# One queue for the image patches, sync for the rest in order of use, and all four embeddings ahead of the first transposes

### Which function is being tuned?

```python
def reference(x, txt, ...):                       # x (4, 3, 196, 196), txt (4, 512, 128)
    h = tok(x)                                    # 14x14 patches of 588 values @ W + b, class token, + pos: (4, 197, 128)
    h = concatenate([h, txt], axis=1)             # (4, 709, 128)
    h = h + attn(layernorm(h), ...)               # qkv, 8 heads, softmax(q k^T * scale + rel. bias), w_out, layernorm, gelu MLP, layernorm
    h = h + ffn(layernorm(h), ...)                # top-2 of 8 experts, each an LSTM over the 4 images
    return h
```

### What does the change do?

The loads are dealt out again. Scalar carries the patches of all images alone, in order; of image 0 the first two slices come first, under a semaphore of their own. Sync carries the token weights, two middle slices of image 0, the position terms, the texts and small weights, and the bias, which now stands ahead of the copies of image 0's keys. TensorE runs `embed(0)` slice by slice with its three sums in three banks, and all four embeddings before the first transposes. VectorE takes the sums of image 3 ahead of `low_dense(0)`. On GpSimd the copies of queries move behind `keep_own(2)` and `keep_own(3)`, and ScalarE runs `apply(2)` before `copy_tokens(1)`.

```diff
@@ -394,7 +394,7 @@
             "zero": ([P, PLACES], F32), "less_mean": ([P, 2, PLACES], F32), "shift": ([P, 2, PLACES], F32), **norm_tiles(PLACES),
         }, "f_")
         S = semaphores(nc, ctx, NORM_SEMS + """
-            weights_in vectors_early ident_in cols_in rows_in heads_in qkv_in
+            weights_in patches_early vectors_early ident_in cols_in rows_in heads_in qkv_in
             patches_in0 patches_in1 patches_in2 patches_in3 text_in0 text_in1 text_in2 text_in3
             bias_in0 bias_in1 bias_in2 bias_in3 bias_in4 bias_in5
             pos_ready own_text_ready tokens_psum tokens_read eps_ready less_mean_ready shift_ready normed_act kept n1_turned xT_ready
@@ -460,8 +460,10 @@
             if kind == KEYS_B:
                 engine.wait_ge(S["k_lo_ready"], b + 1)
 
-        def tokens_bank(b):
-            return ps[:, (b % 2) * BANK:(b % 2 + 1) * BANK]
+        def tokens_psum(b, t):
+
+            first = (0, 2 * BANK, 3 * BANK)[t] if b == 0 else (b % 2) * BANK + t * HID
+            return ps[:, first:first + HID]
 
         def scores_at(n):
             return ps[0:ROWS, (n % 2) * 2 * BANK:(n % 2 + 1) * 2 * BANK]
@@ -488,28 +490,34 @@
             engine.tensor_scalar(keep["att"][:, g, b, :], s["oT"][:, gi % 2, :], keep["b_v"][:, g:g + 1], None, ALU.add
                                  ).then_inc(S["att_ready"], 1)
 
-        def load_image(queue, b):
-            FULL = slice(0, PCH - 1)
-            if b > 0:
-                queue.dma_start(h0[:, b, 1:PLACES, :], d["text"][b]).then_inc(text_in[b], 16)
+        FULL, EARLY, MIDDLE = slice(0, PCH - 1), slice(0, 2), slice(2, PCH - 1)
+
+        def load_patches(queue, b):
             queue.dma_start(patches[:, b, FULL, :], d["patches"][b][:, FULL, :]).then_inc(patches_in[b], 16)
             queue.dma_start(patches[0:LAST_ROWS, b, PCH - 1, :], d["patches"][b][0:LAST_ROWS, PCH - 1, :]).then_inc(patches_in[b], 16)
-            if b == 0:
-                queue.dma_start(h0[:, b, 1:PLACES, :], d["text"][b]).then_inc(text_in[b], 16)
+
+        def load_text(queue, b):
+            queue.dma_start(h0[:, b, 1:PLACES, :], d["text"][b]).then_inc(text_in[b], 16)
 
         @block.sync
         def _(sp):
-            FULL = slice(0, PCH - 1)
             sp.dma_start(w_tok[:, FULL, :], d["tok_W"][:, FULL, :]).then_inc(S["weights_in"], 16)
-            sp.dma_start(w_tok[0:LAST_ROWS, PCH - 1, :], d["tok_W"][0:LAST_ROWS, PCH - 1, :]).then_inc(S["weights_in"], 16)
-            load_image(sp, 0)
+            sp.dma_start(patches[:, 0, MIDDLE, :], d["patches"][0][:, MIDDLE, :]).then_inc(patches_in[0], 16)
+            sp.dma_start(w_tok[0:LAST_ROWS, PCH - 1, :], d["tok_W"][0:LAST_ROWS, PCH - 1, :]).then_inc(patches_in[0], 16)
+            sp.dma_start(pos, d["pos"]).then_inc(S["vectors_early"], 16)
+            sp.dma_start(add, d["add"]).then_inc(S["vectors_early"], 16)
+            load_text(sp, 0)
             sp.dma_start(keep["ident"][:], d["ident"]).then_inc(S["ident_in"], 16)
+            load_text(sp, 1)
             sp.dma_start(s["w_qkv"][:], d["w_qkv"]).then_inc(S["qkv_in"], 16)
             sp.dma_start(s["w_q"][:], d["w_q"]).then_inc(S["qkv_in"], 16)
             sp.dma_start(keep["cols"][:], d["cols"]).then_inc(S["cols_in"], 16)
             sp.dma_start(s["head_of"][:], d["head_of"]).then_inc(S["heads_in"], 16)
-            load_image(sp, 2)
+            load_text(sp, 2)
+            load_text(sp, 3)
             sp.dma_start(keep["rows"][:], every_partition(d["rows"], ROWS_N)).then_inc(S["rows_in"], 16)
+            for i in range(RT):
+                sp.dma_start(s["bias"][:, i, :], d["bias"][:, i, :]).then_inc(bias_in[i], 16)
 
             def stack_keys(b):
 
@@ -522,8 +530,6 @@
                                      src[g * GD:(g + 1) * GD, b % 2, :].bitcast(F32)).then_inc(stacked[b % 2], 16)
 
             stack_keys(0)
-            for i in range(RT):
-                sp.dma_start(s["bias"][:, i, :], d["bias"][:, i, :]).then_inc(bias_in[i], 16)
             stack_keys(1)
             sp.dma_start(s["head_sum"][:], d["head_sum"]).then_inc(loads["closing"], 16)
             for name in ("b_v", "w_out", "w_mlp1", "w_mlp2", "router_w", "pick", "iota"):
@@ -544,10 +550,10 @@
 
         @block.scalar
         def _(act):
-            act.dma_start(pos, d["pos"]).then_inc(S["vectors_early"], 16)
-            act.dma_start(add, d["add"]).then_inc(S["vectors_early"], 16)
-            load_image(act, 1)
-            load_image(act, 3)
+            act.dma_start(patches[:, 0, EARLY, :], d["patches"][0][:, EARLY, :]).then_inc(S["patches_early"], 16)
+            act.dma_start(patches[0:LAST_ROWS, 0, PCH - 1, :], d["patches"][0][0:LAST_ROWS, PCH - 1, :]).then_inc(patches_in[0], 16)
+            for b in range(1, B):
+                load_patches(act, b)
 
             def apply(b):
 
@@ -619,9 +625,9 @@
             apply(1)
             act.wait_ge(S["cols_in"], 16)
             keep_dense(0)
+            apply(2)
             copy_tokens(1)
             copy_values(0)
-            apply(2)
             keep_dense(1)
             copy_values(1)
             apply(3)
@@ -712,17 +718,17 @@
             own_text(0)
             own_text(1)
             norm_terms(0)
+            norm_terms(1)
             own_text(2)
-            norm_terms(1)
-            own_text(3)
             keep_own(0)
             norm_terms(2)
-            spread_queries(0)
+            own_text(3)
             keep_own(1)
             norm_terms(3)
             keep_own(2)
+            spread_queries(0)
+            keep_own(3)
             spread_queries(1)
-            keep_own(3)
             prepare_closing(pool, keep, c, C)
             spread_queries(2)
 
@@ -760,11 +766,10 @@
             def sum_tokens(b):
                 dve.wait_ge(text_in[b], 16)
                 dve.wait_ge(S["tokens_psum"], b + 1)
-                bank = tokens_bank(b)
-                dve.tensor_tensor(h0[:, b, 0, :], bank[:, 0:HID], pos[:, 0, :], ALU.add)
-                dve.tensor_tensor(h0[0:IMG1, b, 1, :], bank[0:IMG1, HID:2 * HID], pos[0:IMG1, 1, :], ALU.add)
+                dve.tensor_tensor(h0[:, b, 0, :], tokens_psum(b, 0), pos[:, 0, :], ALU.add)
+                dve.tensor_tensor(h0[0:IMG1, b, 1, :], tokens_psum(b, 1)[0:IMG1, :], pos[0:IMG1, 1, :], ALU.add)
                 dve.wait_ge(S["own_text_ready"], b + 1)
-                dve.tensor_tensor(h0[0:NQ, b, OWN, :], bank[0:NQ, 2 * HID:3 * HID], h0[0:NQ, b, OWN, :], ALU.add
+                dve.tensor_tensor(h0[0:NQ, b, OWN, :], tokens_psum(b, 2)[0:NQ, :], h0[0:NQ, b, OWN, :], ALU.add
                                   ).then_inc(S["tokens_read"], 1)
                 dve.wait_ge(S["tokens_read"], b + 1)
                 norm_stats(dve, s, S, b, lambda t: h0[:, b, t, :], P, PLACES, TEXT_TILES)
@@ -837,11 +842,11 @@
             text_stats(2)
             sum_tokens(2)
             apply(1)
+            text_stats(3)
+            sum_tokens(3)
             dve.wait_ge(S["cols_in"], 16)
             low_dense(0)
             apply(2)
-            text_stats(3)
-            sum_tokens(3)
             low_dense(1)
             dve.memset(logits_at(LOGIT_BUFS - 1)[:, T:TPAD], 0.0).then_inc(S["padded"], 1)
             apply(3)
@@ -888,14 +893,28 @@
         @block.tensor
         def _(pe):
             def embed(b):
-                pe.wait_ge(patches_in[b], 32)
-                if b >= 2:
-                    pe.wait_ge(S["tokens_read"], b - 1)
-                for t, (first, m) in enumerate(((0, P), (P, IMG1), (N_IMG, NQ))):
+                tiles = tuple(enumerate(((0, P), (P, IMG1), (N_IMG, NQ))))
+
+                def part(t, k, first, m):
+                    rows = LAST_ROWS if k == PCH - 1 else PROWS
+                    return pe.matmul(tokens_psum(b, t)[0:m, :], patches[0:rows, b, k, first:first + m], w_tok[0:rows, k, :],
+                                     start=k == 0, stop=k == PCH - 1)
+
+                if b == 0:
+                    pe.wait_ge(S["weights_in"], 16)
+                    pe.wait_ge(S["patches_early"], 16)
                     for k in range(PCH):
-                        rows = LAST_ROWS if k == PCH - 1 else PROWS
-                        ins = pe.matmul(tokens_bank(b)[0:m, t * HID:(t + 1) * HID], patches[0:rows, b, k, first:first + m],
-                                        w_tok[0:rows, k, :], start=k == 0, stop=k == PCH - 1)
+                        if k == EARLY.stop:
+                            pe.wait_ge(patches_in[0], 48)
+                        for t, (first, m) in tiles:
+                            ins = part(t, k, first, m)
+                else:
+                    pe.wait_ge(patches_in[b], 32)
+                    if b >= 2:
+                        pe.wait_ge(S["tokens_read"], b - 1)
+                    for t, (first, m) in tiles:
+                        for k in range(PCH):
+                            ins = part(t, k, first, m)
                 ins.then_inc(S["tokens_psum"], 1)
 
```

(4 more changed lines are left out.)

### What does the profiler show before the change?

The page is one execution under the profiler, slowest core; times in us unless marked ns, Lnnn a source line. Parts: engine busy times, 40 slices in busy tenths (PEclk is TensorE's granted clock), DMA queues, the critical chain, the costliest instruction groups (busy, mean ns, idle before and its releaser), DMA issues. The chain is left out here.

```text
span 204.4 us, 4431 instructions; the slowest of 8 cores (198.6 to 204.4 us)
## 1 busy us (share of the span) xinstructions
PE 168.6 (83%) x1503; PEld 151.2 (74%) x1503; DVE 129.1 (63%) x443; ACT 115.6 (57%) x314; POOL 76.1 (37%) x164
## 2 busy tenths in 40 slices
PE   0059598962979989998988599988889999999993
PEld 0059496951768879896877599877778898999992
DVE  4005705989367477879667670687858979965533
ACT  0200307653657658766882379846657788767561
POOL 0101824658032107413222241674535535434322
PEclk9999759996799999999999856999969999999999
DMA  5999300689945025992000000000000000000000
GB/s 139 239 310 297 148 3 2 145 233 239 229 105 160 3 53 143 348 340 87 3 0 3 0 5 0 2 0 3 0 0 0 5 0 12 0 3 9 0 3 20
DMA packets 7128, 16.81 MB, mean 82 GB/s; under 512 B 1730, under 2 KB 3410, under 8 KB 6850
## 3 DMA queue, kind: packets, MB, share of 16 engines
q1 hardware_dynamic: 6050, 13.99, 24.6%
q10 hardware_dynamic: 1056, 2.54, 4.1%
HBM read 13.44 MB, written 0.18 MB: 67 GB/s over the span
## 5 line engine op out<-in xcount | busy, mean ns | idle before, releaser
L1190 ACT ACTIVATE e_gate<-ps,k_b 128x181 f32<-128x181 f32 (+3 forms) x120 | 39.0, 378 | 17.9 <-PE ps L1389 16.6
L1389 PE MATMUL ps<-k_n2T,k_Wi 128*128 128x90 f32 (+1 forms) x240 | 44.8, 286 | 0.0
L1389 PEld LDWEIGHTS ps<-k_n2T,k_Wi 128*128 128x128 f32 x240 | 41.3, 210 | 0.2
L1388 PE MATMUL ps<-e_start,k_Wh 128*128 128x181 f32 (+1 forms) x128 | 34.4, 352 | 2.6 <-DVE e_start L1294 2.6
L897 PE MATMUL ps<-f_w_tok,f_shared 128*128 128x128 f32 (+5 forms) x120 | 18.9, 333 | 15.1 <-DMA f_shared<-in_patches 15.1
L897 PEld LDWEIGHTS ps<-f_w_tok,f_shared 128*128 128x128 f32 (+5 forms) x120 | 18.3, 212 | 15.3 <-issue 12.5
L1249 POOL TENSOR_TENSOR e_ig<-e_gate 128x181 f32<-128x181 f32 (+2 forms) x24 | 11.3, 469 | 34.5 <-ACT e_gate L1190 34.5
L1388 PEld LDWEIGHTS ps<-e_start,k_Wh 128*128 128x128 f32 x128 | 20.2, 199 | 5.1 <-DVE e_start L1294 3.3
L650 ACT ACTIVATE f_logits<-f_logits,f_top 120x709 f32<-120x709 f32 x18 | 16.0, 887 | 13.7 <-DVE f_top L829 13.7
L986 PE MATMUL ps<-f_kS,f_q_hi 128*120 128x512 f32 (+1 forms) x48 | 18.3, 383 | 5.7 <-DVE f_top L829 5.7
L829 DVE CUSTOM_DVE_ANT_0 f_logits<-ps,f_bias 120x709 f32<-120x709 f32 x18 | 15.9, 893 | 3.6 <-issue 3.6
(11 more groups left out here) (155 smaller groups left out, 359.3 us busy)
## 6 DMA issues: line engine op xcount, KB each, us to landing
k_Wi<-in_Wi SPq DMA_DIRECT2D x1, 2048.0 KB, 10.3
k_Wh<-in_Wh SPq DMA_DIRECT2D x1, 2048.0 KB, 15.8
f_bias<-in_bias SPq DMA_DIRECT2D x6, 332.3 KB, 8.0
f_kS<-f_k_hi SPq DMA_DIRECT2D x8, 177.5 KB, 2.9
f_kS<-f_k_lo SPq DMA_DIRECT2D x8, 177.5 KB, 3.3
f_shared<-in_patches SPq DMA_DIRECT2D x2, 574.0 KB, 11.5
f_shared<-in_patches ACTq DMA_DIRECT2D x2, 574.0 KB, 12.6
k_Wh<-in_text ACTq DMA_DIRECT2D x2, 384.0 KB, 11.5
```

The source lines that it names most:

```text
L1190: act.activation(gate(u, g), gate_psum(u, g), ACT.Tanh if g == GG else ACT.Sigmoid, bias=keep["b"][:, UNITS[u][1], g:g + 1]).then_inc(S["g ...
L1388: pe.matmul(out, keep["Wh"][:, e, cols], begin(u, H), start=True, stop=False)
L1389: ins = pe.matmul(out[:, 0:x.shape[1]], keep["Wi"][:, e, cols], x, start=st == 0, stop=True)
```

### How fast was the old version?

| | |
|---|---|
| median of 3 runs | 206.32 us (205.58 to 206.34) |
| the profiled execution, its own time | 206.48 us |
| its span on the slowest core (core 3) | 204.4 us; the other cores 198.6 to 203.3 |
| granted TensorE clock, eight cores | 0.933 to 0.966 |
| busy share of the span | PE 83%, DVE 63%, ACT 57%, POOL 37% |
| moved by DMA | 16.81 MB in the whole span |

### Did it help?

New time over old: 0.9589, so faster.

The changed kernel takes 197.15 us in the median of 10 runs (195.24 to 198.73), the kernel before 205.7 us in as many runs beside it. The ratio is 0.9589 with a 95% interval of 0.9541 to 0.9637: 8.55 us faster in the medians, against the 11.1 us forecast. The spans of the cores are 191.8 to 194.9 us.

The account below looks back on a forecast made before the run. Before attention, loads and then TensorE's order were taken to bound the kernel, not work. Terms of 7.8, 3.5 and up to 3.3 us made 14.6 at most; less about 3.5, about 11 stayed: 195.2 us, range 190.5 to 201.

Parts of the forecast that it names:

- the give-back: About 3.5 us subtracted for low clock in the embeddings, text 0 landing late on sync, and keys copied behind 2 MB of bias.
- the step that was right: Ahead of the first attention step: image 1's query copy behind `keep_own(3)` no longer draws out `apply(3)`, up to 3.3 us less.
- the first transposes 7.8 us earlier: Before attention: patches on their own queue let the fourth embedding end near 22.5 us, so transposes start about 7.8 us earlier.
- 3.5 us for `embed(3)` off the path: Between second transposes and second projections: taking `embed(3)` out removes another 3.5 us from the same path.
- Attention and the experts keep what is left: After the first attention step: attention and experts follow at their old pace and keep about 11 us of gain.
- The rival of the prediction: Patches with gaps, clock at 1.2 GHz, embeddings 6.6 us each, transposes no earlier, keys delayed: 207.5 us; chance of slower 0.04.

### Why was the prediction right, and where its terms were off?

The forecast was 195.2 us with a range of 190.5 to 201; the kernel took 197.15 us (205.7 before). The direction and the range held. The terms did not all. In the mean of the cores 2.2 us of the gain lay ahead of the first transposes, 1.2 between the second transposes and the second projections, 3.6 from there to the first attention step and 1.2 behind it. The forecast had 7.8, 3.5, 3.3 and nothing, and gave back 3.5. So that the sum came near is in part luck: two terms were too large, by 5.6 and 2.3 us, and the give-back, put on other causes, and the 1.2 us that nobody forecast took away more than half of that again.

**Main cause, and the step that was right.** The prediction said that the last normalisation on VectorE ahead of attention, `apply(3)`, was drawn out by GpSimd's copies of queries, and that the new GpSimd order would free up to 3.3 us. In the traces it is the largest part of the gain: of the 7.0 us by which the first attention step came earlier, 3.6 lie between the second projections and that step. `apply(3)` fell from 4.09 to 0.80 us in the mean of the cores, and it stands directly ahead of the first attention step. With the copy of image 1's queries moved alone in the kernel before, the time fell from 205.45 to 201.11 us; with it alone undone in the changed kernel, the time rose from 197.15 to 199.37 us. Of the 4.3 us of the first run about 1.1 are chance, since its first transposes came that much earlier with nothing changed ahead of them, so the move is worth some 2.2 to 3.2 of the 8.55 us. The rest of the engine order is worth 3.7 us on top of the new loads and this move; `embed(3)` early is part of it, and so is the later copy of image 0's queries, with which `apply(2)` fell from 3.05 to 0.85 us. No run takes these apart. The Trainium skill, page "SBUF — State Buffer", section "Who interferes with whom", says that `tensor_scalar` on VectorE can take the port pair it shares with GpSimd and that one fully blocks the other for a whole instruction; the traces agree: in the changed kernel with the copy moved back `apply(3)` took 2.96 us and ended 0.09 us after GpSimd's second copy.

**The step that failed: the first transposes 7.8 us earlier.** They came 4.06 us earlier on the slowest cores and 2.2 us in the mean of eight (28.31 to 26.15 us). The prediction took the arrival of the patches as the gate and had the fourth embedding end near 22.5 us. The patches did come early: the second embedding ended at 16 us. But the third and fourth embeddings use the PSUM banks of images 0 and 1, VectorE frees these only once the texts are in, and text 0 was read 1.9 us later than before (16.78 against 14.89). It has as much ahead of it on sync as it had (967 KB against 960), since 384 KB of position terms took the place of most of image 0's patches; why the same amount took longer there was not tried. With the 384 KB of position terms left out, the transposes started 2.8 us earlier, at 23.32 us. The new loads alone, with three embeddings ahead of the transposes instead of four, brought these to 24.39 us. In four of the eight cores the third and fourth embeddings also ran in part at 1.2 GHz and took 8.51 to 9.50 us together instead of 6.85 to 7.44, about 1 us in the mean of the cores. A further 2.0 us of the miss come from the base: the 7.8 us were counted from the slowest core (30.32 us), whose `embed(2)` ran at the lower clock throughout, while the mean of the cores was 28.31.

**Mis-sized: 3.5 us for `embed(3)` off the path.** The way from second transposes to second projections shortened by 1.2 us, since the second projections waited for others now. In three cores VectorE came last, which reads the keys of image 0 only behind the sums of image 3; in five it was ScalarE, whose copy of the transposed tokens the new order puts behind `apply(2)`. The two lie close: on core 0 they ended at 33.35 and 33.44 us. What the early embedding gave instead was, as far as the runs show, the clock. With the new loads and the moved copy but `embed(3)` and the rest of the engine order as before, every core ran its first projection in 2.60 to 2.73 us instead of 1.46, the way from first to second transposes grew from 5.01 to 7.59 us, and the kernel took 200.87 us. TensorE had stood idle for 1.82 to 3.34 us ahead of the transposes there. In the Trainium skill, page "TensorE: Matmul & The Clock Gate", section "What's actually happening", TensorE's clock follows how busy the engine has lately been; this agrees with a granted clock of 0.59 after an idle gap of 2.38 us in the kernel before with the new loads alone.

**The 3.5 us given back** were put on low clock in the embeddings, a late text and keys copied behind the bias. The text was late. The low clock came too, with about 1 us in the embeddings, and in two of the eight cores the second projection took 2.71 us instead of about 1.45. Both belong to the two steps above, which together fell short by 7.9 us, more than what was given back. A delay of keys by the bias shows nowhere ahead of the first attention step.

**"Attention and the experts keep what is left"** held: the first attention step came 7.0 us earlier, the mean span is 8.2 us shorter. The last 1.2 us were not forecast. The mean granted clock rose from 0.948 to 0.964, which goes with it; no run isolated this.

**The parts do not stand alone.** The new loads alone gave 203.75 us. The engine programs with the old loads gave 204.07 us, with an interval of the ratio that includes 1 (0.9912 to 1.0069). With the new loads alone TensorE stands idle ahead of the transposes, and in five of eight cores the first projection is slow; in the changed kernel the early embedding stands in that place and no first projection is slow. The early embedding without the loads delays the transposes by 2.6 us. The rival of the prediction, four embeddings at 6.6 us each, did not come about: on the slowest core three of the four took 3.54 to 3.57 us, and on the core with the longest ones the third and fourth took 9.50 us together.

### What carries over to other kernels?

Look for one instruction that takes several times longer in one place than in another of the same shape, and see what GpSimd does then: moving GpSimd's bulk copies behind the instruction that everybody waits for was the cheapest part here, and one of the two large ones. When a load is moved forward, list every wait between it and the work it should free, the release of PSUM banks by another engine among them; the slowest of these inputs decides. Independent work for TensorE in a gap ahead of a critical chain may pay through the clock even where it delays the chain's start: here the chain started 1.6 us later and the kernel was 3.7 us faster, though other moves had a share in that.

### What did the runs show of the hardware?

The wait for the shared access can fall on a single instruction. These are the instructions of `apply(3)` in the kernel before, core 3, by line (durations in ns: min/median/max):

```profile
L784 DVE TENSOR_SCALAR k_Wi<-k_Wh,f_mom,f_rstd x3: 334/348/3580, 44.9 to 48.6; 128x128 f32<-128x128 f32 x3
```

GpSimd at that time, start us and us:

```profile
45.06 0.48 POOL L682 TENSOR_TENSOR k_n1b<-k_Wi,k_rows 90x128 f32<-90x128 f32 x1
...
45.51 0.45 POOL L683 TENSOR_TENSOR k_h0b<-k_Wh,k_rows 90x128 f32<-90x128 f32 x1
...
45.92 1.38 POOL L695 TENSOR_TENSOR f_q_hi<-f_qT_hi,f_head_of 128x720 fp32r<-128x720 f32 x1
...
47.26 1.38 POOL L695 TENSOR_TENSOR f_q_lo<-f_qT_lo,f_head_of 128x720 fp32r<-128x720 f32 x1
```

And the changed kernel with the copy moved back:

```profile
L789 DVE TENSOR_SCALAR k_Wi<-k_Wh,f_mom,f_rstd x3: 284/1415/1422, 39.6 to 41.1; 128x128 f32<-128x128 f32 x3
```

Before, one VectorE instruction took 3580 ns, from 45.15 to 48.73 us, while GpSimd ran four instructions without a break from 45.06 to 48.64 us, none longer than 1.38 us. So it was held through all four and did not get in between two of them. With the copy moved back, two instructions were held for about 1.4 us each, one copy's length. What decides between the two patterns stays open.
